# Query tiles loaded in pairs by another queue, late input casts in the attention loop, and two deviations moved in ScalarE's order

### Which function is being tuned?

```python
def _L0_attn_ref(x, Wqkv, bqkv, Wo, bo):
    B, S, C = x.shape                  # 8, 2048, 4096
    d = C // 4                         # 1024, one head
    qkv = jnp.einsum('bsc,cf->bsf', x, Wqkv) + bqkv
    qkv = qkv.reshape(B, S, 3, d)
    q, k, v = (qkv[:, :, 0], qkv[:, :, 1], qkv[:, :, 2])
    attn = jnp.einsum('bqd,bkd->bqk', q, k) * (1.0 / jnp.sqrt(d))
    attn = jax.nn.softmax(attn, axis=-1)
    out = jnp.einsum('bqk,bkd->bqd', attn, v)
    return jnp.einsum('bqd,dc->bqc', out, Wo) + bo

def _L0_ffn_ref(x, up, down, perm):    # 16 groups of 256 channels, 1024 in the middle
    t = x.reshape(-1, 4096)[:, perm].reshape(-1, 16, 256)
    t = jax.nn.gelu(jnp.einsum('bhd,hdm->bhm', t, up), approximate=False)
    t = jnp.einsum('bhm,hmd->bhd', t, down).reshape(-1, 4096)
    return t[:, jnp.argsort(perm)].reshape(x.shape)

x = x + _layernorm(_L0_attn_ref(_layernorm(x), Wqkv, bqkv, Wo, bo))
x = x + _layernorm(_L0_ffn_ref(_layernorm(x), up, down, perm))
```

### What does the change do?

Query tiles 6 to 9 (7 to 10, counted from one) are loaded as two pairs by GpSimd, behind the output bias and ahead of u, and no longer by SyncE; tiles 10 to 15 are loaded as three pairs by SyncE, behind the transposes of tiles 7, 9 and 11. All of them go to the four places of `qT_a`, and there are five semaphores in place of four. The three casts of x tiles 13 to 15 to `xc_scr` move from the start of the attention stage into the first three rounds of GpSimd's loop. Casts of the feed-forward weights start in that loop at round 2, not 0, and four of them move to the job stage (steps 13 to 16). ScalarE computes the deviation of tile 4 ahead of `item_out(7)` and that of tile 7 ahead of `item_out(9)`, and applies Ln once to a constant at its start.

```diff
--- before.py
+++ after.py
@@ -97,12 +97,8 @@
 BLOCKS += [_k for _j in range(NJ) for _m in range(7) for _k in blocks_after(_j, _m)]
 
 
-def q_buf(t):
-    return t if t < 6 else (t - 6) % 4
-
-
-def q_count(t):
-    return sum(q_buf(i) == q_buf(t) for i in range(6, t + 1)) + (q_buf(t) < 2)
+Q_IN = [(0, 1)] * 4 + [(1, 1)] * 2
+Q_IN += [(3, 1)] * 2 + [(4, 1)] * 2 + [(0, 2)] * 2 + [(2, 1)] * 2 + [(0, 3)] * 2
 
 
 def moved(t, b=3):
@@ -199,6 +195,7 @@
     u = [sb(f"u{i}", [128, C], BF16, R + (16 + 8 * i) * KB) for i in range(2)]
     q_first = [sb("qT_a", [128, 8, 512], BF16, B), sb("qT_b", [128, 8, 256], BF16, R)]
     qT = [q_first[i // 4][:, :, i % 4 * 128:(i % 4 + 1) * 128] for i in range(6)]
+    qT += [q_first[0][:, :, i % 4 * 128:(i % 4 + 1) * 128] for i in range(10)]
     junk = sb("junk", [128, 1024], BF16, M + 4352)
 
     h2T = sb("h2T", [128, CT, 256], BF16, slot(KT_AT[0]))
@@ -252,6 +249,7 @@
     nmr1 = small("nmr1", [128, 8])
     at[0] = at_p
     gelu_in = small("gelu_in", [128, 1])
+    ln_in = small("ln_in", [128, 1])
     mv4 = small("mv4", [128, 2, 2])
     ve4 = small("ve4", [128, 2])
     rstd4 = small("rstd4", [128, T])
@@ -326,7 +324,7 @@
         s_qk = sem("qk_out")
         s_st = [sem(f"qev{i}_stored") for i in range(4)]
         s_es = [sem(f"ev{i}_stored") for i in range(2)]
-        s_q = [sem(f"qT{i}_in") for i in range(4)]
+        s_q = [sem(f"qT{i}_in") for i in range(5)]
         s_S = sem("S_made")
         s_mx = sem("max_self")
         s_nm = sem("nmax")
@@ -410,7 +408,8 @@
             def _(g):
                 g.memset(cst[:, 0:1], EPS)
                 g.memset(cst[:, 1:2], -EPS)
-                g.memset(cst[:, 2:4], -0.5).then_inc(s_cst.h, 1)
+                g.memset(cst[:, 2:4], -0.5)
+                g.memset(cst[:, 4:5], 1.0).then_inc(s_cst.h, 1)
 
                 def load_x(t):
                     for j in range(4):
@@ -475,8 +474,9 @@
                             g.wait_ge(s_hs[t % 2].h, 16)
                         load_x8(t)
                     elif 7 <= s < 19:
-                        cast_ud(nud)
-                        nud += 1
+                        for _i in range(2 if 13 <= s < 17 else 1):
+                            cast_ud(nud)
+                            nud += 1
 
                 g.wait_ge(s_pm.h, made(42, M2))
                 for i in range(2):
@@ -491,13 +491,13 @@
                 for i in range(2):
                     g.wait_ge(s_es[i].h, 16 * stores_before(NJ + i))
                 g.dma_start(out=bo_sb[1][:], in_=bo_h[:, 2048:]).then_inc(s_bo.h, 16)
+                for t in (6, 8):
+                    g.wait_ge(s_S.h, t - 4)
+                    g.dma_start(out=q_first[0][:, :, (t - 6) * 128:(t - 6) * 128 + 256],
+                                in_=q_hh[t // 4, :, :, t % 4 * 128:t % 4 * 128 + 256]
+                                ).then_inc(s_q[Q_IN[t][0]].h, 16)
                 for t in range(2):
                     g.dma_start(out=u[t][:], in_=x_h[t * 128:(t + 1) * 128, :]).then_inc(s_u[t].h, 16)
-
-                for i in range(3):
-                    g.wait_ge(s_av.h, 3 * i + 2)
-                    g.dma_start(out=xc_hh[i], in_=x_h[(i + 13) * 128:(i + 14) * 128, :]
-                                ).then_inc(s_xc.h, 16)
 
                 def pow_x(t):
                     g.wait_ge(s_v3.h, t + 1)
@@ -523,8 +523,11 @@
                             src = x_h[(t + 1) * 128:(t + 2) * 128, :]
                         g.dma_start(out=u[(t + 1) % 2][:], in_=src
                                     ).then_inc(s_u[(t + 1) % 2].h, 16)
+                    if t < 3:
+                        g.dma_start(out=xc_hh[t], in_=x_h[(t + 13) * 128:(t + 14) * 128, :]
+                                    ).then_inc(s_xc.h, 16)
                     for _i in range(2):
-                        if nud < 32:
+                        if t >= 2 and nud < 32:
                             cast_ud(nud)
                             nud += 1
                     if t >= 1:
@@ -621,14 +624,14 @@
                     if j == 42:
                         sy.wait_ge(s_pm.h, made(42, M6))
                         sy.dma_start(out=v_sb[0][:], in_=v_hh[:]).then_inc(s_vlo.h, 16)
+                for i in range(2):
+                    sy.wait_ge(s_es[i].h, 16 * stores_before(NJ + i))
 
                 def load_q(t):
-                    if t in (8, 12):
-                        sy.wait_ge(s_es[t // 4 - 2].h, 16 * stores_before(NJ + t // 4 - 2))
-                    sy.wait_ge(s_S.h, t - 5 if t < 10 else t - 3)
-                    sy.dma_start(out=qT[q_buf(t)],
-                                 in_=q_hh[t // 4, :, :, (t % 4) * 128:(t % 4 + 1) * 128]
-                                 ).then_inc(s_q[q_buf(t)].h, 16)
+                    sy.wait_ge(s_S.h, t - 2)
+                    sy.dma_start(out=q_first[0][:, :, (t - 6) % 4 * 128:(t - 6) % 4 * 128 + 256],
+                                 in_=q_hh[t // 4, :, :, t % 4 * 128:t % 4 * 128 + 256]
+                                 ).then_inc(s_q[Q_IN[t][0]].h, 16)
 
                 def load_wf(gi):
                     sy.wait_ge(s_ud[gi // 4].h, 16 * 8)
@@ -660,12 +663,10 @@
                     sy.dma_start_transpose(attnT[:, :, (t % 4) * 128:(t % 4 + 1) * 128],
                                            probs[:]).then_inc(s_at.h, 16)
 
-                for t in range(6, 10):
-                    load_q(t)
                 for t in range(4, T):
-                    if 10 <= t + 4 < T:
-                        load_q(t + 4)
                     probs_transpose(t)
+                    if t in (7, 9, 11):
+                        load_q(t + 3)
 
                 sy.wait_ge(s_S.h, T)
                 load_xf(0)
@@ -836,10 +837,7 @@
                                 t1_block(*block)
 
                 def scores(t, side, banks, last=True):
-                    if t < 6:
-                        tn.wait_ge(s_q[t // 4].h, 16)
-                    else:
-                        tn.wait_ge(s_q[q_buf(t)].h, 16 * q_count(t))
+                    tn.wait_ge(s_q[Q_IN[t][0]].h, 16 * Q_IN[t][1])
                     for b in banks:
                         if t == 0:
                             tn.wait_ge(s_kl.h, 16 * 8)
@@ -861,7 +859,7 @@
                             tn.wait_ge(s_ex.h, t)
                         for dt in range(8):
                             i = tn.matmul(ps_s[side][:, b * 512:(b + 1) * 512],
-                                          qT[q_buf(t)][:, dt],
+                                          qT[t][:, dt],
                                           kT[dt // 2][:, dt % 2, b * 512:(b + 1) * 512],
                                           start=(dt == 0), stop=(dt == 7))
                     if last:
@@ -984,6 +982,7 @@
             def _(s):
                 s.wait_ge(s_ini.h, 32)
                 s.wait_ge(s_cst.h, 1)
+                s.activation(ln_in[:], cst[:, 4:5], AF.Ln)
 
                 def rstd_1(t):
                     s.wait_ge(s_va1.h, t + 1)
@@ -1051,15 +1050,18 @@
                     rstd_1(t)
                     t1_out(t)
                 for n in range(NI):
+                    if n == 7:
+                        rstd_1(4)
+                    elif n == 9:
+                        rstd_1(7)
                     item_out(n)
                     if n == 7:
-                        for t in (4, 5):
-                            rstd_1(t)
-                            t1_out(t)
+                        t1_out(4)
+                        rstd_1(5)
+                        t1_out(5)
                         rstd_1(6)
                     elif n == 9:
                         t1_out(6)
-                        rstd_1(7)
                     elif n == 11:
                         t1_out(7)
```

### What did one profiled run look like?

One profiled execution on the slowest core, in us unless ns is written; L12 is line 12 of the kernel. 1 busy time (PEld: TensorE's weight loads), 2 busy tenths in 40 slices (PEclk: granted clock), 3 DMA queues, 4 the chain that ended last, 5 costly groups with the idle time before them and its releaser, 6 DMA issues.

```text
span 1626.2 us, 32340 instructions; the slowest of 8 cores (1615.4 to 1626.2 us)
## 1 busy us (share of the span) xinstructions
PE 1540.3 (95%) x12288; PEld 1182.4 (73%) x12288; DVE 857.9 (53%) x1424; ACT 652.6 (40%) x819; POOL 203.8 (13%) x368
## 2 busy tenths in 40 slices
PE   3889999999999999999699999999999999999995
PEld 3778999888888888844244444444688888888884
DVE  7575666665433433341361662636646656655655
ACT  3231222214001111121251452434767777766775
POOL 4100101010101101100010110101102111111110
PEclk8999999999999999999799999999999999999998
DMA  9994898989887676699575994998987678767655
GB/s 148 166 165 78 128 147 160 176 135 145 137 137 117 98 111 105 125 194 150 98 147 100 152 166 87 185 205 247 283 251 198 182 189 178 203 191 200 177 131 207
DMA packets 163062, 260.10 MB, mean 160 GB/s; under 512 B 110080, under 2 KB 115200, under 8 KB 151296
## 3 DMA queue, kind: packets, MB, share of 16 engines
q0 software_dynamic: 42352, 174.08, 58.0%
q1 hardware_dynamic: 120560, 83.95, 21.3%
HBM read 284.21 MB, written 80.74 MB: 224 GB/s over the span
## 4 chain that ended last, share of the span: by engine, by line
PE 84%; DMA 6%; DVE 3%; SPq 3%; issue 2%; ACT 1%; POOL 0%; DVEq 0%; POOLq 0%; ACTq 0%
PE bank L812 31%; PE ps_f L976 14%; PE ps_m L962 14%; PE ps_p L908 10%; PE ps_s L863 5%; PE ps_p L893 5%; PE ps_g L770 4%; SPq L629 3%; DMA attnT<-probs 2%; PE ps_t L744 1%; DMA u<-x 1%; DVE bnst L1199 1%; DMA x_scr<-u 1%; DMA xh<-h_scr 1%; DMA fb<-wk 1%
## 5 line engine op out<-in xcount | busy, mean ns | idle before, releaser
L812 PE MATMUL bank<-A,fb 128*128 128x256 bf16 x2816 | 316.7, 273 | 1.5 <-DVE A L1236 1.5
L812 PEld LDWEIGHTS bank<-A,fb 128*128 128x128 bf16 x2816 | 275.3, 98 | 33.5 <-issue 1.7
L1153 ACT ACTIVATE midT<-ps_m 128x1024 bf16<-128x1024 f32 x256 | 248.1, 1020 | 117.1 <-PE ps_m L962 116.5
L812 PE MATMUL bank<-S,fb 128*128 128x256 bf16 x2112 | 243.6, 273 | 2.2 <-ACT sd L1032 2.2
L962 PE MATMUL ps_m<-h2T,ud_sb 128*128 128x256 bf16 x2048 | 244.6, 273 | 0.6 <-ACT midT L1153 0.5
L976 PE MATMUL ps_f<-ud_sb,midT 128*128 128x256 bf16 x2048 | 244.3, 273 | 0.0
L908 PE MATMUL ps_p<-wo_sb,oT 128*128 128x512 bf16 x1024 | 222.8, 379 | 3.0 <-DVE pb L1432 3.0
L812 PEld LDWEIGHTS bank<-S,fb 128*128 128x128 bf16 x2112 | 205.9, 98 | 26.2 <-issue 2.5
L962 PEld LDWEIGHTS ps_m<-h2T,ud_sb 128*128 128x128 bf16 x2048 | 199.9, 98 | 24.8 <-issue 1.1
L976 PEld LDWEIGHTS ps_f<-ud_sb,midT 128*128 128x128 bf16 x2048 | 200.4, 98 | 23.2
L908 PEld LDWEIGHTS ps_p<-wo_sb,oT 128*128 128x128 bf16 x1024 | 100.2, 98 | 124.0 <-issue 3.4
(11 more groups left out here) (105 smaller groups left out, 1416.4 us busy)
## 6 DMA issues: line engine op xcount, KB each, us to landing
out<-ob POOLq DMA_DIRECT2D x56, 512.0 KB, 4.1
fb<-wk POOLq DMA_DIRECT2D x32, 512.0 KB, 9.4
fb<-wv POOLq DMA_DIRECT2D x32, 512.0 KB, 7.9
x_scr<-u POOLq DMA_DIRECT2D x16, 1024.0 KB, 15.4
xf<-x_scr SPq DMA_DIRECT2D x16, 1024.0 KB, 7.2
ud_sb<-ud_scr SPq DMA_DIRECT2D x16, 1024.0 KB, 22.3
xq<-x_scr POOLq DMA_DIRECT2D x56, 256.0 KB, 5.6
u<-x POOLq DMA_DIRECT2D x13, 1024.0 KB, 13.5
```

The lines of the kernel that those rows point to most:

```text
L812: i = tn.matmul(to, b_form(s, m)[:, ct, :], a_form(un, m)[:, ct, :], start=(fresh and ct == 0), stop=(ct == 15), skip_group_check=not fresh)
L1153: s.activation(midT[gg % 2][:, 4 * h:4 * h + 4, :], ps_m[h][:], AF.Gelu).then_inc(s_gel.h, 1)
```

### What were the times without the change?

| what | us |
|---|---|
| time, median of 3 (lowest, highest) | 1635.68 (1632.16, 1857.42) |
| the profiled execution: time, span | 1627.73, 1626.2 |
| TensorE busy, whole span | 1540.3 (95%) |
| TensorE busy in 777 to 793 us | 0.64 of 16.00, granted clock 0.64 |
| `exp` of tile 4 on ScalarE, begins and ends | 731.91, 733.88 |
| GpSimd issues `bo_hi`, then u tiles 0 and 1 | 712.67, 713.19 |
| `bo_hi`, u tiles, issue to landing | 34.0; 40.1 and 46.9 |
| GpSimd issues the three casts to `xc_scr` | 736.27, 746.63, 756.98 |
| `xc_scr`, issue to landing, median of 3 | 33.6 |
| transposes of `probs` in 700 to 900 us, issue to landing, lowest, median, highest | 4.3, 8.4, 33.5 |

### Did it help?

Run time went down by 1.2%.

The changed kernel takes 1613.24 us (median of 4, 1613.14 to 1615.63). Its time is 0.9877 of the time before, with a 95% interval of 0.9853 to 0.9901: 1.2% faster. (Runs in which the cores of one die took much longer at a lower granted clock, as two of the four of the kernel before with 1845.52 and 1857.42 us, are left out of the ratios and medians from here on.) The profiled execution took 1613.26 us with a span of 1611.7 us.

What follows compares the result with a forecast made beforehand. The prediction took TensorE to set the time almost everywhere, with one long idle wait where the change acts. It summed 1635.7 - 18.3 - 1 = 1616.4, say 1616 us, range 1608 to 1624.

Steps and rivals of the forecast that it cites:

- one gap of 15.4 us: TensorE's idle wait after the projection of tile 0, before the scores of tile 6; claimed to vanish, 15.4 us off.
- 2.9 us for scores that ran long after it: Scores behind TensorE's wait took 10.0 us against 7.1 at a lower granted clock; claimed to lose the 2.9 us.
- the two credited parts: Moved query loads let tile 4's transpose issue earlier, moved casts of x clear its way; together 18.3 us off.
- had it issued at 734: SyncE's transpose of tile 4, issued at 756.8 behind query loads, was claimed to be issuable at about 734 without them.
- the 1 us at the start: At the start VectorE waits 1.6 us for tile 4's deviation and TensorE for that tile; about 1 us off.
- The earlier deviation of tile 7: The 5.0 us wait for tile 7 ends in work TensorE does not yet need; claimed gain: nothing.
- 0 to 2 us: Allowance for the moved casts, which carry the same bytes in stages with room in the DMA queues.
- The strong way to slower: Query pair lands some 25 us late behind output weights, u tiles hold up VectorE: about 1645 us; over 2% slower: 0.02.

### Why was the prediction right in its sum and wrong in its cause?

**Main cause of the measured outcome.** TensorE no longer stands idle before the scores of tile 6, because the three casts of x tiles 13 to 15 (2 MB of f32 each, written back as bf16) no longer fill GpSimd's DMA queue while SyncE's DMA transposes tile 4 of `probs`; the exponentials of the next tile, and with them the banks for those scores, wait for that transpose. The transpose landed 33.5 us after its issue before the change and 6.3 us after it. With the casts alone put back it took 35.7 us, and the kernel's time was 0.998 of the time before; with the query loads alone put back on SyncE it took 7.9 us, and the time was 0.989 of before, the same within the interval as the whole change (0.988). In the mean of the eight cores the transpose took 5.9, 23.8, 33.7 and 42.9 us to land with none, two, three, and three and two half-sized casts in the queue; TensorE's gap was 0, 5.4, 15.3 and 24.6 us and the span 1605.0, 1615.5, 1624.3 and 1633.0 us.

**Right: the size and where it acts.** The prediction took away one gap of 15.4 us and 2.9 us for scores that ran long after it. After the change the scores start at 777.56 with no idle ahead of them and take 7.07 us where they took 10.01. The attention stage became 17.0 us shorter in the mean of the eight cores (466.4 to 449.4 us), where the kernel before has a gap of 14.8 and scores 2.3 longer in the same mean, and the time fell by 1.2% to 1613.2 us; 1616 was forecast. That the sum came out was in part luck: it needed only that the gap close, whichever of the two credited parts closed it. The 2.9 us is the granted clock. These are stretches of the run with the casts put back (stretch and its length, busy us of TensorE, its weight loads, VectorE, ScalarE and GpSimd, granted clock, DMA share, GB/s):

```profile
775.00:780.00 5.00, 4.14 (x20) 1.66 (x17) 2.27 (x6) 0.00 (x0) 0.00 (x0) 1.00 1.00 106
...
785.00:790.00 5.00, 0.00 (x0) 0.00 (x0) 0.00 (x0) 0.00 (x0) 0.00 (x0) 0.50 0.80 106
...
795.00:800.00 5.00, 3.50 (x9) 1.30 (x10) 0.16 (x1) 4.68 (x8) 0.00 (x0) 0.50 0.53 101
```

The clock is granted in full until TensorE stops at 779, falls to 0.50 (1.2 GHz of 2.4) in the gap, and is still there when the scores begin at 796.5; they take 9.4 us. Without a gap it stays at 1.00 from 777 to 793 us and they take 7.07.

**Wrong: when the transpose can be issued.** The prediction read the chain of waits to say that the query loads hold SyncE's queue until 756.7 and that the transpose is issued only then for that reason, and had it issued at 734 once they were gone. It was issued at 757.09. The loads did hold the queue, for 34.7 and 9.5 us, but ended just as another condition came true: the first transpose of a group overwrites `attnT`, so it waits for the last product of attention and v of the group before, which TensorE ends at 756.5, 0.2 us before the loads do. The kernel's text says so (`s_av` in `probs_transpose`). After the change, with the loads out of the way, the wait comes into view; there the product ends at 757.0. This is the queue's own part of the table of waits after, 690 to 790 us:

```profile
SPq L659 <- ACT probs L1092: 46.9, 3, 20.5
SPq L662 <- PE ps_p L891: 22.5, 1, 22.5
```

The second line is that wait: from the end of `exp` at 734 to 757 the queue stands at it. The chain follows what ended last, and of two conditions that end within 0.2 us it names one. Removing the one it names gains nothing by itself: with the query loads moved and only the casts put back, the transpose was issued at 758.5 and the gap was 17.4 us; with the query loads alone put back they kept SyncE's queue for 59 us, and there was no gap.

**Wrong: that both parts of the change were needed.** The prediction credited the moved query loads with the issue and the moved casts with the landing; the casts earn all of it. The query tiles arrive in time in either form. In the mean of the eight cores the transpose lands after 7.0 us with the old loads, and after 5.9 and 6.6 in the two runs with the pairs and without the casts; what that gives lies off the path: `exp` of tile 5 waits for its row maximum until 766.7.

**How the casts hold a transpose from another queue.** A transpose issued 0.4 us ahead of the last of three casts took 35.7 us, and with two more casts issued behind it 44.0. With two, three and five casts it came through 1.5 to 1.8 us after the last of them (782.8 after 781.1, 794.2 after 792.4, 802.9 after 801.4). The counts of packets show why. In the changed kernel the whole transpose is 2080 packets on SyncE's queue, of 0.52 MB in all, and they pass from 757 to 765 us. With the casts put back, SyncE's queue and GpSimd's passed 112 packets each from 765 to 790 us, the casts' of 2.62 MB and the transpose's of 0.03; once the casts were through, 1953 packets of the transpose passed in 5 us. With the two further casts it was 192 and 191 packets from 765 to 795 us. The Trainium skill, "DMA: Bandwidth & Descriptors", section "Queues, rings and completion order", says that each DMA engine "round-robins between the queue rows it has work for, at *packet* granularity". These counts agree: one packet of the one queue for one of the other. The turns are equal in number and not in size, some 23 KB (an estimate, 2.62 MB by 112) against some 250 bytes (0.52 MB by 2080). At 112 packets in 25 us the transpose's 2080 would take over 400 us, an estimate, so it ends when the casts do.

**Not settled: the 1 us at the start.** The prediction gave 1 us to the earlier deviation of tile 4. VectorE has it 3.2 us after that tile's statistics instead of 4.9, but the statistics of tile 5 end at 78.5 in both, held by the loads. With ScalarE's part put back the time was 0.9886 of before beside 0.9877, and the first product of the jobs starts at 120.9 and 122.7 us in the mean of the cores in the two runs with the old order, and from 121.2 to 123.0 in the five with the new one. No run shows the term of 1 us. The earlier deviation of tile 7 does end VectorE's wait (5.0 us before, 0.8 after), and gains nothing, as predicted.

**Right: the moved casts cost little.** The wait for the last quarter of `pb` near 1058 us, which ends with the store of a u tile and the load into it (16.8 and 18.2 us to land on the slowest core, 15.5 and 17.3 before), is 2.9 us in the mean of the cores and was 2.5 before; on the slowest core it is 5.7 us and was 3.0. The prediction had allowed 0 to 2 us. The four weight casts that went to the job stage have no run of their own; that stage was 1.2 us longer, less than the 1.8 us by which the start alone differs between two runs of the same order.

**The strong way to slower** had the query pairs land late behind the output weights; that did not come. They landed 34.0 and 29.3 us after their issue at 715.0 and 721.1, by 750.4, and were wanted from 777 on.

### What carries over to other kernels?

Where a chain of waits goes through an issuing queue, read every condition of the instruction that follows before crediting the queue: here two ended 0.2 us apart, and with only the named one removed the time was 0.998 of before. A DMA in another queue was not independent of a long backlog of casts here: a 6 us transpose took 24 to 44 us beside two to five of them, whichever was issued first, so a transfer on the critical path is kept clear of them in time, not by choice of queue. And a right sum is no proof of its cause; undoing each part alone showed that one of the two credited parts did it all.

### What did the runs show of the hardware?

A 2 MB cast from DRAM to DRAM in the queue added 9.9 us to the landing of a transpose (23.8 us with two, 33.7 with three), and two of 1 MB issued behind it another 9.2. With three casts the DMA engines counted as 95 to 100% busy from 765 to 780 us while the core moved 106 to 107 GB/s, and in the kernel before as fully busy from 785 to 790 us, mostly with packets of SyncE's queue, at 205; so a full share of busy time does not say how much is moved. Beside a queue with large packets, SyncE's queue with packets of some 250 bytes got as many turns and about a hundredth of the bytes. Scores behind a gap of 6.3 us, with the clock at 0.50 as they began, took 9.83 us instead of 7.07, as much as behind gaps of 15.4, 17.4 and 25.6 us (10.01, 9.40 and 8.71): what a gap costs beyond itself did not grow with it here.
